# Slot logits and piece products: contraction of 192 taken as 128 + 64, the 64-row products side by side, and two of five third pieces on GpSimd

### Which function is being tuned?

```python
h = patches(x) @ W + b + pos_emb                       # 768 -> 192
h = h + attn0(layernorm(h))                            # 12 heads
h = h + soft_moe(layernorm(h))                         # the stages that the change touches
h = h + attn1(layernorm(h))                            # 6 heads, rope
h = h + routed_moe(layernorm(h))                       # 32 experts, top 2 x 2

# soft_moe: E = 4 experts with S = 256 slots, H = 768
logits = einsum('bnd,esd->bnes', x, phi)
dispatch = softmax(logits, axis=1); combine = softmax(logits over (e, s))
slots = einsum('bnd,bnes->besd', x, dispatch)
h = gelu(einsum('besd,edh->besh', slots, w1) + b1)
y = einsum('besh,ehd->besd', h, w2) + b2
out = einsum('besd,bnes->bnd', y, combine)
```

### What does the change do?

`xn` gets 64 more columns. For `ln1` alone GpSimd writes columns 128 to 191 a second time behind column 191, and TensorE transposes two pieces of 128 columns: the second piece then holds dimensions 128 to 191 twice, on partitions 0 to 63 and 64 to 127 of `wideT`. `phi` and `w1` are laid out to match on 128 partitions: first the rows 0 to 127, then, half as wide, rows 128 to 191 of the left half of the columns on partitions 0 to 63 and of the right half on partitions 64 to 127. So a pair of halves is now two products of 128 rows and two of 64 rows, one on the lower and one on the upper partitions, each into its own bank. In the hidden pieces the third pieces of e = 2 and e = 4 are computed by GpSimd; `rest` has three buffers in place of two; `three` becomes two semaphores, and all who waited for it wait for both.

```diff
 def layernorm(..., wide=False):
+        if wide:
+            @block.gpsimd
+            def _(pool):
+                for i in range(TILES):
+                    pool.wait_ge(xn_ready, i + 1)
+                    pool.tensor_copy(g.xn[:, i, D:D + KQ], g.xn[:, i, P:D]).then_inc(twice_ready, 1)
...
+                if wide:
+                    pe.wait_ge(twice_ready, i + 1)
+                    for k in range(NKD):
+                        tr = pe.transpose(psT[i // 2][:, at + k * P:at + (k + 1) * P], g.xn[:, i, k * P:(k + 1) * P], g.ident[:])
...
 # slot_weights, logits(i)
                 for half in range(2):
-                    for k in range(NKD):
-                        mm = pe.matmul(cl[:, i % 2, half, :], g.xnT[:, k, i * P:(i + 1) * P],
-                                       g.phi[:, k, half * 512:(half + 1) * 512], start=(k == 0), stop=(k == NKD - 1))
+                    pe.matmul(cl[:, i % 2, half, :], g.wideT[:, 0, i * P:(i + 1) * P], g.phi[:, half * 512:(half + 1) * 512],
+                              start=True, stop=False)
+                for half in range(2):
+                    rows = slice(half * KQ, (half + 1) * KQ)
+                    mm = pe.matmul(cl[:, i % 2, half, :], g.wideT[rows, 1, i * P:(i + 1) * P], g.phi[rows, ALL_SLOTS:],
+                                   start=False, stop=True)
...
 # hidden_pieces
-        rest = s.sb("rest", [P, 2, ALL_SLOTS])
+        rest = s.sb("rest", [P, 3, ALL_SLOTS])
...
+        ON_POOL = (2, 4)
+        def wait_thirds(eng, i, e):
+            pooled = sum(x <= e for x in ON_POOL)
+            eng.wait_ge(three_dve, (STEPS - len(ON_POOL)) * i + e + 1 - pooled)
+            if pooled or i:
+                eng.wait_ge(three_pool, len(ON_POOL) * i + pooled)
...
+            for n, (i, e) in enumerate(steps):        # gpsimd
+                if e in ON_POOL:
+                    pool.wait_ge(two, n + 1)
+                    pool.tensor_tensor(piece(i % 2, 2, e), left(n, e), piece(i % 2, 1, e), ALU.subtract).then_inc(three_pool, 1)
...
                     for half in range(2):             # tensor
-                        for k in range(NKD):
-                            at = (e - 1) * HID + half * HALF
-                            mm = pe.matmul(gps[n % 4][:, half, 0:HALF], g.xnT[:, k, i * P:(i + 1) * P],
-                                           g.w1[:, k, at:at + HALF], start=(k == 0), stop=(k == NKD - 1))
+                        pe.matmul(gps[n % 4][:, half, 0:HALF], g.wideT[:, 0, i * P:(i + 1) * P],
+                                  g.w1[:, e - 1, half * HALF:(half + 1) * HALF], start=True, stop=False)
+                    for half in range(2):
+                        rows = slice(half * KQ, (half + 1) * KQ)
+                        mm = pe.matmul(gps[n % 4][:, half, 0:HALF], g.wideT[rows, 1, i * P:(i + 1) * P], g.w1[rows, e - 1, HID:],
+                                       start=False, stop=True)
...
-                if n >= 2:                            # vector
-                    dve.wait_ge(three, n - 1)
+                if n >= 3:
+                    wait_thirds(dve, *steps[n - 3])
                 dve.tensor_tensor(left(n, e), gps[n % 4][:, :, 0:half_of(e)], piece(i % 2, 0, e), ALU.subtract).then_inc(rest1, 1)
-                if n >= 1:
+                if n >= 1 and steps[n - 1][1] not in ON_POOL:
                     third(n - 1)
-            third(len(steps) - 1)
...
 # build
-                g.w1 = pre.sb("w1", [KD, NKD, SLOT_E * HID])
+                g.w1 = pre.sb("w1", [P, SLOT_E, HID + HALF])
-                    g.phi = lgt.sb("phi", [KD, NKD, ALL_SLOTS])
+                    g.phi = lgt.sb("phi", [P, ALL_SLOTS + ALL_SLOTS // 2])
```

More of the change, by code:

```diff
@@ L145, in _, with layernorm @@
             dve.wait_ge(h_done, TILES)
-def layernorm(nc, g, stage, banks=None, loads=(), loaded=None):
+def layernorm(nc, g, stage, banks=None, loads=(), loaded=None, wide=False):
     with Scope(nc, stage) as s:
@@ L194, in _ @@
                 pe.wait_ge(xn_ready, i + 1)
[L195 to L197 removed]
+                at = i % 2 * NKD * P
+                if wide:
+                    pe.wait_ge(twice_ready, i + 1)
+                    for k in range(NKD):
+                        tr = pe.transpose(psT[i // 2][:, at + k * P:at + (k + 1) * P], g.xn[:, i, k * P:(k + 1) * P], g.ident[:])
+                else:
+                    for k in range(NKD):
+                        tr = pe.transpose(psT[i // 2][0:KD, at + k * P:at + (k + 1) * P], g.xn[:, i, k * KD:(k + 1) * KD], g.ident[:])
                 tr.then_inc(t_ready, 1)
@@ L205, in _ @@
                 act.wait_ge(t_ready, 2 * j + 2)
+                rows = P if wide else KD
                 for k in range(NKD):
-                    src = psT[j][0:KD, :].rearrange("p (i k c) -> p i k c", i=2, k=NKD)[:, :, k, :]
-                    dst = g.xnT[:, k, 2 * j * P:(2 * j + 2) * P].rearrange("p (i c) -> p i c", i=2)
+                    src = psT[j][0:rows, :].rearrange("p (i k c) -> p i k c", i=2, k=NKD)[:, :, k, :]
+                    dst = g.wideT[0:rows, k, 2 * j * P:(2 * j + 2) * P].rearrange("p (i c) -> p i c", i=2)
                     act.activation(dst, src, ACT.Copy).then_inc(xnT_done, 1)
@@ L772, in hidden_pieces @@
         gps = [s.ps(f"gps{i}", [P, 2, 512]) for i in range(4)]
-        b_in, step, g_ready, one, rest1, two, three, b_done, g_out = (
-            s.sem(n) for n in ("b_in", "step", "g_ready", "one", "rest1", "two", "three", "b_done", "g_out"))
+        b_in, step, g_ready, one, rest1, two, three_dve, three_pool, b_done, g_out = (
+            s.sem(n) for n in ("b_in", "step", "g_ready", "one", "rest1", "two", "three_dve", "three_pool", "b_done", "g_out"))
         out_done = g.g_out
@@ L778, in hidden_pieces, with piece, left @@
         steps = [(i, e) for i in range(TILES) for e in range(STEPS)]
+        ON_POOL = (2, 4)
         def half_of(e):
             return 512 if e == 0 else HALF
+        def wait_thirds(eng, i, e):
[3 more added lines that the diff above has]
+                eng.wait_ge(three_pool, len(ON_POOL) * i + pooled)
+        def piece(buf, k, e):
+            at = slice(WIDE, ALL) if e == 0 else slice((e - 1) * HID, e * HID)
+            return gp[:, buf, k, at].rearrange("p (a c) -> p a c", a=2)
+        def left(n, e):
+            return rest[:, n % 3, 0:2 * half_of(e)].rearrange("p (a c) -> p a c", a=2)
         @block.sync
@@ L792, in _ @@
             for i in range(TILES):
-                sp.wait_ge(three, STEPS * i + 1)
+                wait_thirds(sp, i, 0)
                 store(i, slice(WIDE, ALL))
                 for half in range(2):
-                    sp.wait_ge(three, STEPS * i + 2 * half + 3)
+                    wait_thirds(sp, i, 2 * half + 2)
                     store(i, slice(half * WIDE // 2, (half + 1) * WIDE // 2))
@@ L1643, in layouts, with wide @@
     a["mask_k"] = c(np.broadcast_to(mk[:, None, :], (24, 6, P)))
-    a["phi"] = kd(np.asarray(L0_ffn_phi).reshape(ALL_SLOTS, D).T)
-    a["w1"] = kd(np.asarray(L0_ffn_w1).transpose(1, 0, 2).reshape(D, SLOT_E * HID))
+    def wide(w):
+        half = w.shape[-1] // 2
+        return c(np.concatenate([w[..., :P, :], np.concatenate([w[..., P:, :half], w[..., P:, half:]], -2)], -1))
+    a["phi"] = wide(np.asarray(L0_ffn_phi).reshape(ALL_SLOTS, D).T)
+    a["w1"] = c(wide(np.asarray(L0_ffn_w1)).transpose(1, 0, 2))
     a["b1"] = c(np.asarray(L0_ffn_b1).reshape(P, SLOT_E * HID // P))
```

20 lines of the change are left out of this document (8 added, 12 removed).

### Where does the old version spend its time?

One profiled execution on the slowest core, in us unless ns is written; L12 is line 12 of the kernel. 1 busy time (PEld: TensorE's weight loads), 2 busy tenths in 40 slices (PEclk: granted clock), 3 DMA queues, 4 the chain that ended last, 5 costly groups with the idle time before them and its releaser, 6 DMA issues. The chain is left out here.

```text
span 1187.8 us, 22388 instructions
## 1 busy us (share of the span) xinstructions
PE 1058.0 (89%) x7440; PEld 707.2 (60%) x7440; DVE 422.4 (36%) x1117; ACT 690.4 (58%) x1389; POOL 252.3 (21%) x273
## 2 busy tenths in 40 slices
PE   8799987997999999999999997965269999999993
PEld 7368644664344444444444545344159999999992
DVE  2177596875011111111111113675932222222220
ACT  0377595767998888788878881272023434343331
POOL 0152032000000000000000000100445555555532
PEclk9899897998999999999999998997569999999997
DMA  9100001787955454454445511004079999999994
GB/s 296 48 1 1 1 1 68 285 314 284 173 122 125 111 125 117 108 125 116 113 114 121 122 39 45 0 1 128 1 252 302 308 311 313 306 306 309 306 288 83
DMA packets 72366, 183.79 MB, mean 155 GB/s; under 512 B 15632, under 2 KB 30320, under 8 KB 71964
## 3 DMA queue, kind: packets, MB, share of 16 engines
q1 hardware_dynamic: 59212, 166.26, 46.8%
q0 software_dynamic: 12640, 16.16, 7.0%
q10 hardware_dynamic: 432, 0.26, 0.1%
HBM read 147.54 MB, written 36.67 MB: 155 GB/s over the span
## 5 line engine op out<-in xcount | busy, mean ns | idle before, releaser
L1032 ACT ACTIVATE sle_H<-sle_hp 128x1024 f32<-128x1024 f32 x384 | 367.5, 1024 | 59.3 <-PE sle_hp L969 59.3
L1452 ACT ACTIVATE ext_H<-ext_hp,ext_bias 128x128 f32<-128x128 f32 x378 | 104.3, 375 | 173.2 <-issue 153.5
L986 PE MATMUL sle_up<-sle_H,sle_cw 128*32 128x512 f32 (+1 forms) x2048 | 193.0, 494 | 0.0
L1410 PE MATMUL ext_yp<-ext_w,ext_H 128*128 128x192 f32 x756 | 141.3, 337 | 2.6 <-ACT ext_H L1452 2.0
L1047 DVE STREAM_TRANSPOSE sle_UT<-sle_up 128x256 f32<-128x256 f32 x64 | 37.3, 583 | 292.7 <-PE sle_up L986 292.7
L1410 PEld LDWEIGHTS ext_yp<-ext_w,ext_H 128*128 128x128 f32 x756 | 122.5, 191 | 10.4 <-issue 3.0
L969 PE MATMUL sle_hp<-keep_G,keep_dT 99*128 99x512 bf16 (+1 forms) x512 | 102.5, 334 | 10.6 <-PEq L767 5.7
L986 PEld LDWEIGHTS sle_up<-sle_H,sle_cw 128*32 128x32 f32 x2048 | 53.8, 109 | 87.4 <-issue 73.8
L954 POOL COPY sle_cw<-keep_CT 128x128 f32 (+1 forms) x64 | 18.7, 293 | 394.3 <-PE sle_up L986 394.2
L969 PE MATMUL sle_hp<-sle_G,sle_dT 99*128 99x512 bf16 (+1 forms) x512 | 100.0, 327 | 1.1 <-ACT sle_H L1032 1.1
L1395 PE MATMUL ext_hp<-ext_xT,ext_w 128*128 128x128 f32 x756 | 95.8, 277 | 0.0
(11 more groups left out here) (248 smaller groups left out, 1334.0 us busy)
## 6 DMA issues: line engine op xcount, KB each, us to landing
ext_w<-W SPq DMA_DIRECT2D x126, 576.0 KB
pieces<-hid_gp SPq DMA_DIRECT2D x16, 1152.0 KB, 4.9
keep_G<-pieces SPq DMA_DIRECT2D x32, 288.0 KB, 3.9
sle_G<-pieces SPq DMA_DIRECT2D x32, 288.0 KB, 3.9
pieces<-hid_gp SPq DMA_DIRECT2D x8, 768.0 KB, 4.3
keep_G<-pieces SPq DMA_DIRECT2D x32, 192.0 KB, 3.7
sle_G<-pieces SPq DMA_DIRECT2D x32, 192.0 KB, 3.8
emb_x<-xT SPq DMA_DIRECT2D x6, 512.0 KB, 5.8
```

The costliest lines, as they stand in the source:

```text
L986: mm = pe.matmul(to[32 * e:32 * e + 32], cw[:, p, 2 * e + grp, :], H[:, p, h:h + width], start=(p == 0 and grp == 0), stop=(p == 1 and grp ...
L1032: act.activation(H[:, p, WIDTH * k:WIDTH * (k + 1)], hp[k % DEEP][:].rearrange("p a c -> p (a c)"), ACT.Gelu_apprx_tanh).then_inc(gelu_don ...
L1410: mm = pe.matmul(yp[:, 0:D], H[:, q, c, :], w2[:, q, c, :], start=(c == 0), stop=(c == HC - 1))
L1452: act.activation(H[:, q, c, :], hp[q][:, c % 2, (c // 2) * P:(c // 2 + 1) * P], ACT.Gelu, bias=bias[:, q, c:c + 1]).then_inc(gelu_done, 1)
```

### How long did it take before?

| | |
|---|---|
| three runs | 1186.14, 1186.73, 1189.52 us; median 1186.73 |
| the profiled execution | 1189.59 us, its span 1187.8 us (1.8 us lie around the span) |
| mean granted TensorE clock | 0.943 |
| busy share of the span | PE 89%, PEld 60%, ACT 58%, DVE 36%, POOL 21% |
| hidden-pieces stage | 188.2 to 286.7 us |

### What did the forecast say?

No engine bounds the whole: ScalarE limits the logits, TensorE the hidden pieces. Terms -7.8 - 0.9 + 0.4 + 1.9 + 0.3 - 4.8 - 0.6 = -11.5 us from the median 1186.73 gave 1175.2 us, range 1165 to 1181.5.

### What happened to the run time?

Change in run time: -1.5%.

The changed kernel takes 1170.97 us (median of six runs, 1167.92 to 1177.68) against 1189.51 for the kernel before on the same chip: ratio 0.985, 95% interval 0.9823 to 0.9877. The forecast was 1175.2, range 1165 to 1181.5. The starts of the stages show where the time went.

The account below looks back on a forecast made before the run.

Parts of the forecast that it names:

- Pieces on TensorE: Hidden pieces: 64-row products pair, a trip to 64 rows and back costs 0.40 us; step 2.58 to 2.335, -7.8 us.
- Trips hidden: Rival, hidden pieces and logits: wide products cover the row changes; step 1.935, tile 8.62, total 1166 us; chance 0.13.
- half pairs: Rival, hidden pieces and logits: only the middle two records overlap, a pair costs 3 slots; total 1184.0 us; chance 0.08.
- in sequence: Rival, hidden pieces and logits: 64-row products don't overlap, each step 2.58 + 0.40; total 1195.1 us; chance 0.04.
- Logits: Logits stage: 0.47 us saved per tile, only the first two on the path, the others hidden behind ScalarE; -0.9 us.
- The stall: Hidden pieces, tile 5: faster TensorE waits 2.5 us over a late store instead of losing 0.56; +1.9 us.
- Thirds: Hidden pieces: third pieces on GpSimd, about 1.45 us each, stay hidden except the stage's last one; +0.4 us.
- rival of a lock between VectorE and GpSimd: Hidden pieces: the two engines exclude each other, VectorE needs 10.65 us per tile, +3.4; total 1178.6 us; chance 0.08.
- Doubled columns: ln1: GpSimd's 64-column copies follow VectorE tile by tile, only the last is late by its own length; +0.3 us.
- Loads and clock: First attention's start: w1 at 410 instead of 220 GB/s, -4.8 us; less clock loss after shorter idle, -0.6 us.
- no earlier: Rival, first attention's start: the loads come no earlier for TensorE; total 1180.6 us; chance 0.12.

Follow-up runs that it names:

- second profile: The changed kernel run again unaltered, beside the three combined edits on one chip: 1170.7 us, ratio 0.9846 to the kernel before; profiled span 1169.03 us.
- one_side: Changed kernel with both 64-row products of the hidden pieces on the lower 64 rows, so none run side by side: 1188.23 us, ratio 0.9983.
- full_rows: Changed kernel with the 64-row products of the hidden pieces on all 128 rows, no pair and no change of rows: 1177.66 us, ratio 0.9909.
- half_trips: Changed kernel with two steps' 128-row products first, then both steps' 64-row pairs: 1171.03 us, ratio 0.984.
- loads_alone: Kernel before with only phi and w1 laid out and loaded on 128 partitions, products still 96 rows: 1182.56 us, ratio 0.9943.
- w1_two_loads: Kernel before with w1, still on 96 partitions, loaded in two transfers of 12,288 bytes per partition: 1188.99 us, ratio 1.0004.

### Why was the prediction right, point by point?

The products, the logits, the stall and the loads came as forecast in mechanism. The gain as a whole was larger: the sum was -11.5 us, the medians differ by 18.5. That the time still came within 4.2 us of the forecast is partly luck: its base, the median of the first three runs, was 2.8 us below that of all six. In the second profile (18.8 us shorter) the 7.3 us that the sum lacks are 2.6 in the first attention and `ln1`, 1.5 in the hidden pieces, 1.3 in the wait for the loads and 1.8 in stages that the diff doesn't touch.

- *Pieces on TensorE.* Right in mechanism and size: step 2.33 for a forecast 2.335, tile 10.16 for 10.22. "Trips hidden", "half pairs" and "in sequence" fall with it; the last would look like `one_side`, where the gain of the whole change shrinks to 0.17%. The Trainium skill's span model (TensorE: Matmul & The Clock Gate, "Measured speedup vs the span model") has no trip in it; an estimate by it, with six records' time of 0.3225 us, puts the step at 1.94. The trace shows 2.33.
- *Logits.* 1.02 us on the first two tiles for a forecast 0.9, 0.96 over the stage.
- *The stall.* 2.35 for 2.5, at the store and step named. It cost 12.58 for a tile of 10.16, 2.42; before, 0.56. The stage's sum came out 1.6 us better than forecast (-7.1 for -5.5), mainly through its first tile: 13.66 before, 11.71 after, 1.95 less where 0.98 was counted. It starts at the lower clock in both; the clock came back 5.0 us after the tile's start before and 3.3 after. I priced all eight tiles at the full clock. The sooner return seems to go with what the change does ahead of this stage, not with the pieces' pairs: over the profiles the clock came back 5.0 to 9.1 us after the stage's start in the four with the old logits and 3.1 to 3.9 in eight of the nine with the new ones, `full_rows` among them (5.1 in `half_trips`). The reason wasn't tried.
- *Thirds.* A third on GpSimd takes 1.64 us, not 1.45, and stays hidden: the stage's tail, from TensorE's end by its starts (265.26) to the last third's (269.78), is 4.5 us as against 4.39, 0.1 more where 0.4 was counted. The cost of the rival of a lock between VectorE and GpSimd, tiles of 10.65 us, didn't come; the lock itself wasn't tested: of 16 thirds on GpSimd none overlaps one of VectorE's by more than 0.05 us. VectorE's L902, which reads PSUM and SBUF, does run beside them, at its usual 0.96.
- *Doubled columns.* GpSimd's last copy ends 0.30 us behind VectorE's last column (120.51 and 120.21), the 0.3 that was counted. Whether it reaches the total isn't shown: TensorE came to the transposes at 119.36, behind products at the lower clock and 1.5 us after VectorE's first column began, and waited for none. From the layernorm's start to the first logits it took 9.26 us (8.55 before), but 9.69 in `loads_alone`, which has no doubled columns.
- *Loads and clock.* Here the sizes were off, by the clock first: I counted -4.8 for the wait and -0.6 for the clock. The wait gave 5.6 to 6.1 (`phi` gains too, which the sum left out), and "no earlier" falls with it. With 1.32 us of idle the clock didn't fall, so the 16 records gained the whole 2.24; I had taken the nearest gap, 2.30 us, as the model. Part of this is luck: `full_rows`, with the same loads, lost 1.7 us to a fall there. I had also let the fall at 66.92 stand; it is missing in both profiles of the changed kernel but stands in `half_trips` (58.2 to 61.6), so it comes and goes with the change in place. By itself this part measures 6.8 us.
- *What has no term.* In the second profile the slot experts gave 1.3 us: before, the clock stood at 0.50 from 497.0 to 500.4, after it didn't. The later stages gave 0.6 together. These shift from run to run; the row of the second attention alone lay between 130.7 and 141.5 us over the profiles.

So the measured 18.5 us are, by the experiments, 6.8 for the loads and 6.7 for the pair against full rows with the stall that it brings (1177.66 less 1170.97, from two chips; the clock fall in the profile of `full_rows` may be in it). The other 5 hold the logits (1.0) and the first tile; the rest of them is within the intervals of these medians and isn't settled.

### What carries over to other kernels?

Two half-height float32 products side by side take the time of one, so each pair saves a product (here 0.64 us), but each change between 128 and 64 rows costs about a third of a 384-column product (0.20 us), and a trip is two changes: count pairs per change, and group several steps' pairs behind one change, if the buffers then don't make the engine wait longer. Before crediting a new layout with a gain, look who stands behind its loads in the queue: here the order of three lines gave as much. A faster engine reaches the same late store sooner; mend the store first, or the gain turns into a wait, and a long wait into a slower clock.

### What did the runs show that was not expected?

- A trip costs the same with and without a pair in it (0.39 and 0.40 us), in two equal parts of 0.20.
- The clock after a gap: 1.32 and 2.35 us of idle were followed by no fall, 5.52 us (`half_trips`) and 7.00 by 5.1 and 4.5 us of products at 1.2 GHz, up to 246.0 and 43.0. Between them nearly one length did both: 1.97 us was followed by a fall (`full_rows`), 1.95 by none (`loads_alone`), and the 2.30 us before 65.48, which stands at the same place in all thirteen profiles, by a fall of 3.4 us in four of them (before, `loads_alone`, `w1_two_loads`, `half_trips`) and by none in nine. Length alone doesn't tell.
- 96 partitions load at 220 to 245 GB/s, whether a row is 24,576 or 12,288 bytes; 128 at 410 to 438.
